# Softmax sums inverted one quarter per run of value products, and the row-maximum transposes three tiles later, in an fp32 attention plus feed-forward kernel

## The chip, the cores and the metric

The kernel runs on one core of one Trainium2 chip. The metric is device time in microseconds (us), the median of the runs shown. Engines: PE is TensorE (PEld its weight loads), DVE is VectorE, ACT is ScalarE, POOL is GpSimd, SP is SyncE, which here only issues DMAs.

## The reference

`x` is 4 x 2048 x 512. After a layer norm, attention with 16 heads of width 32 and a token-shifted feed-forward are both applied to the normed input, and both are added to `x`:

```python
xn = _layernorm(x)
q, k, v = xn @ W_q.T, xn @ W_k.T, xn @ W_v.T          # 16 heads of 32
scores = where(causal, q @ k.T, -inf)                 # per batch and head, 2048 x 2048
ctx = softmax(scores / sqrt(32)) @ v
# xr, xk: each token mixed with the one before it
out = x + (ctx @ W_o.T + b_o) + sigmoid(xr @ W_r.T) * (square(relu(xk @ W_k2.T)) @ W_v2.T)
```

## The kernel before, in words

There are three stages, one after the other: `project_and_ffn` (projections and feed-forward), `attention`, and `project_out`. The change is in `attention`.

**Groups, blocks, steps.** `attention` works through 16 groups (4 batches x 4 sets of 4 heads). A group has four query blocks j = 0 to 3 of 512 rows, and block j needs 4, 8, 12 or 16 key tiles of 128. So a group has 40 steps, one per key tile: block 0 is steps 0 to 3, block 1 steps 4 to 11, block 2 steps 12 to 23, block 3 steps 24 to 39. The code counts steps as `x` or `n`, and a finished block is a unit `u`. Groups go in pairs, one pair per turn of a loop; `PEEL` steps are written out ahead of the loop, so a turn goes from step `PEEL` of an even group to the same step of the next even group. Groups are numbered from 0 here; groups 1, 3, ..., 15 are odd.

**A step.** PE makes four transposed score tiles (`scores_t`, L952, with a triangle of masks L958 on the diagonal), ACT takes their exponentials into `probs` (L815). At every even step PE also runs the value products of the two steps before (`weigh`, into `o_ps`, L967) and the sums of an older pair (`total`, into `s_ps`, L967), which POOL had added up (L790). That run stands between the second and the third score tile of the step.

**Row maxima.** Softmax needs the row maxima ahead of its scores. So between the score tiles PE computes the plain scores a second time, 84 list entries ahead (`ENTRY`; L936 into `scores`), and DVE takes the maxima (L871, and L876 on the diagonal). When a block's maxima are complete, DVE reduces and negates them (L882), PE transposes them (L928, an entry of its own in the list), DVE copies the row out (L863), and SP writes it by four small DMAs (L705) into an extra row of `q_stack`. The scores of a block cannot begin before its row has landed: PE waits for `m_ld[j]` in front of the first score tile of the block. `share_out` decides by a model of costs how many entries follow each of the five pieces of a step.

**End of a block.** ACT copies `o_ps` one step and `s_ps` three steps after the end. DVE inverts the copied sums in four quarters of 128 columns (L898). POOL multiplies (`o_norm`, L797) behind the pair addition of its step, and SP stores the result (L724).

**The order on SP.** SP's queue is one fixed list. In it the store of a finished block stands in front of the row of maxima that comes next:

```python
if u >= 1:
    store_o(g0, u - 1)            # waits for o_norm of the block before
if j < NB - ROWS_AHEAD:
    store_m(sp, g, par, ROWS_AHEAD + j)   # row of block 2 (j = 0) or 3 (j = 1), this group
```

`ROWS_AHEAD` is 2, so at j = 0 the store of the last group's block 3 stands in front of the row of this group's block 2, which PE needs at step 12. (The very first group has no store in front.) Behind the row stands a load of the queries two groups on (`load_q`).

Of the kernel before, what the change touches and what calls it, by code (L numbers as in the profile page):

```python
# [18 lines left out]
NB = T // BLK  # L19
ET = D // P  # L20
TT = BLK // P
# [488 lines left out]
def attention(nc, q_hi, q_lo, k_hi, k_lo, v_all, ctx_t):  # L510
# [8 lines left out]
    STEPS = [TT * (j + 1) for j in range(NB)]  # L519
    S0 = [sum(STEPS[:j]) for j in range(NB)]  # L520
    NSTEP = sum(STEPS)
    NPAIR = NSTEP // 2
    NPR = 5
    NX = 3


    ENTRY = []
    for j in range(NB):
        chunks = [(j, h, r, c) for h in range(HG) for r in range(TT) for c in range(j + 1)]
        ENTRY += chunks[:2 * NX] + ([(j - 1,)] if j else []) + chunks[2 * NX:]  # L530
    ENTRY.append((NB - 1,))
    NENT = len(ENTRY)

# [2 lines left out]
    AHEAD = 84  # L536
    ROWS_AHEAD = sum(len(x) == 1 for x in ENTRY[:AHEAD])

    def share_out():

        LATENCY = 250
        pieces = []
        for n in range(NSTEP):
            j = max(j for j in range(NB) if S0[j] <= n)
            r = n - S0[j] - j * TT
            w = BLK - max(r, 0) * P
            qk = (max(w, 2 * P) + (P if r >= 0 else 0)) / 2.4 + 50
            invert = 870 if 2 <= n - S0[j] <= TT + 1 else 0  # L550
            pieces += [(qk, invert), (qk, 0), (3 * (4 * w / 2.4 + 70) if n % 2 == 0 else 0, 0), (qk, 0), (qk, 0)]
        entries = ENTRY[AHEAD:] + ENTRY[:AHEAD]

        def cost(x):
            return 200 if len(x) == 1 else 30 + (BLK if x[3] < x[0] else (x[2] + 1) * P) / 0.96

        def place(rate, slack):
            out, begun, now, dve, spare, freed, neg = [], 0, 0, 0, 0, [0] * NX, 0
            for own, invert in pieces:
                now += own  # L560
                dve = max(dve, now) + invert if invert else dve
                spare += own * rate - invert
                first = begun
                while begun < NENT and spare >= 0:
                    x = entries[begun]
                    ready = max(freed[-NX] + LATENCY / 2, neg + LATENCY / 2 if len(x) == 1 else 0)
                    if now + slack < ready:
                        break
                    now = max(now, ready)
                    spare -= cost(x)  # L570
                    mm = P / 2.4 if len(x) == 1 else max(BLK if x[3] < x[0] else (x[2] + 1) * P, 2 * P) / 2.4
                    now += mm
                    dve = max(dve, now + LATENCY) + cost(x)
                    freed.append(dve)
                    if x[1:] == (HG - 1, TT - 1, x[0]):
                        neg = dve = dve + 330
                    begun += 1
                out.append((AHEAD + first, AHEAD + begun))
            return out

        for slack in range(0, 1000, 50):
            for percent in range(50, 125):
                out = place(percent / 100, slack)
                if out[-1][1] >= AHEAD + NENT:
                    return out
        return out

    SHARE = share_out()
    NPIECE = len(SHARE) // NSTEP

    def step(x):


        over, n = divmod(x, NSTEP)
        j = max(j for j in range(NB) if S0[j] <= n)
        return over, j, n - S0[j], n

    def unit_ended(x, last):


        over, j, kt, n = step(x)
        return over * NB + j if x >= 0 and kt == STEPS[j] - 1 and not (last and over == 2) else None

    PEEL = 8
    NPAIRS = NG // 2
    PAIR = 2 * NSTEP

# [1 line left out]
    BEFORE = 40  # L611
    PEELED = SHARE[PEEL * NPIECE - 1][1] - BEFORE

    def entries_of(x, last, peeled=False):


        if peeled:
            cuts = [BEFORE + PEELED * k // (PEEL * NPIECE) for k in range(x * NPIECE, (x + 1) * NPIECE + 1)]
            return [[(0, e) for e in range(a, b)] for a, b in zip(cuts, cuts[1:])]
        over, j, kt, n = step(x)  # L620
        pieces = [[(over + p // NENT, p % NENT) for p in range(*SHARE[n * NPIECE + k])] for k in range(NPIECE)]
        return [[x for x in piece if not (last and x[0] >= 2)] for piece in pieces]
# [10 lines left out]
    with ExitStack() as ctx:  # L633
# [48 lines left out]
        with nc.Block() as block:  # L682
# [76 lines left out]
            @block.gpsimd  # L759
            def _(pool):  # L760
                nc.gpsimd.memset(ones[:], 1.0).then_inc(cst, 1)
                nc.gpsimd.memset(ident[:], 1.0).then_inc(cst0, 1)
                nc.gpsimd.memset(tri[:], 0.0).then_inc(cst0, 1)
                nc.gpsimd.memset(ident_b[:], 1.0).then_inc(cst0, 1)
                nc.gpsimd.memset(tri_b[:], 0.0).then_inc(cst0, 1)
                pool.wait_ge(cst0, 4)
                nc.gpsimd.affine_select(out=ident_b[:], in_=ident_b[:], compare_op=ALU.is_equal, fill=0.0, base=0,
                                        pattern=[[-1, P]], channel_multiplier=1).then_inc(cst, 1)
                nc.gpsimd.affine_select(out=tri_b[:], in_=tri_b[:], compare_op=ALU.is_ge, fill=MASKED, base=0,
                                        pattern=[[1, P]], channel_multiplier=-1).then_inc(cst, 1)  # L770
                nc.gpsimd.affine_select(out=ident[:], in_=ident[:], compare_op=ALU.is_equal, fill=0.0, base=0,
                                        pattern=[[-1, P]], channel_multiplier=1).then_inc(cst, 1)
                nc.gpsimd.affine_select(out=tri[:, BLK - P:BLK], in_=tri[:, BLK - P:BLK], compare_op=ALU.is_ge,
                                        fill=MASKED, base=0, pattern=[[-1, P]], channel_multiplier=1).then_inc(cst, 1)
                pool.wait_ge(cst, 5)
                for s in range(2):

                    nc.gpsimd.memset(ks[s][QK_ROWS:QK_ROWS + 1, :, :].bitcast(F32), 1.0).then_inc(one_rows, 1)
                pool.wait_ge(one_rows, 2)

                def at(g0, x, last):
                    over, j, kt, n = step(x)
                    g = g0 + over
                    if n % 2 == 1 and not (last and over == 2):

                        col = max(kt - j * TT, 0) * P
                        pool.wait_ge(ex_done, (g * NSTEP + n + 1) * HG)
                        pool.wait_ge(pv_done, g * NSTEP + n)
                        even, odd = pr[(x - 1) % NPR], pr[x % NPR]
                        nc.gpsimd.tensor_tensor(even[:, :, col:], even[:, :, col:], odd[:, :, col:], ALU.add)\  # L790
                            .then_inc(pair_done, 1)
                    u = unit_ended(x - 7, last)
                    if u is not None:

                        pool.wait_ge(rc_done, (g0 * NB + u + 1) * TT)
                        pool.wait_ge(o_st[u % 2], (g0 * NB + u - u % 2) * 8 + DMA_FIRST)
                        nc.gpsimd.tensor_tensor(o_n[u % 2][:], o_sb[u % 2][:], s_sb[u % 2][:], ALU.mult)\  # L797
                            .then_inc(on_done, 1)

                for x in range(PEEL):  # L800
                    at(0, x, False)
                with pool.Fori(0, NPAIRS - 1) as i:
                    for x in range(PEEL, PAIR + PEEL):
                        at(2 * i, x, False)
                for x in range(PEEL, PAIR + PEEL):
                    at(NG - 2, x, True)

            @block.scalar
            def _(act):
# [28 lines left out]

                for x in range(PEEL):
                    at(0, x, False)  # L840
# [7 lines left out]
            def _(dve):  # L848
# [37 lines left out]
                    take(0, 0, e, first=True)  # L886

                def at(g0, x, last, peeled=False):
                    for piece in entries_of(x, last, peeled):
                        for over, e in piece:  # L890
                            take(g0, over, e, first=peeled)
                    for piece in range(TT):

                        u = unit_ended(x - 3 - piece, last)
                        if u is not None:
                            dve.wait_ge(s_cp, g0 * NB + u + 1)
                            sums = s_sb[u % 2][:, piece * P:(piece + 1) * P]
                            nc.vector.reciprocal(sums, sums).then_inc(rc_done, 1)  # L898

                for x in range(PEEL):  # L900
                    at(0, x, False, peeled=True)
# [304 lines left out]
```

## Time and profile before

| | us |
|---|---|
| median of 3 runs | 3667.04 (3665.07 to 3668.88) |
| the profiled execution, its own time | 3667.66 |
| its span, first to last instruction | 3665.9 |
| PE busy | 3540.4 (97% of the span) |
| DVE busy | 2267.7 (62%) |
| ACT busy | 1726.9 (47%) |
| POOL busy | 1579.1 (43%) |

The profiled execution's own time is the span and 1.8 us around it. Busy time of PE is modelled from the starts of pipelined matmuls, so a full PE may still hold short waits. A wait is put down to the engine whose semaphore came last.

### The profile page before, as it was taken

The numbers are of one execution on the slowest core, as the hardware profiler recorded it, in microseconds if no ns is written. First come the engines' busy times: TensorE is split into PE (matmuls) and PEld (weight loads), VectorE is DVE, ScalarE is ACT, GpSimd is POOL, SyncE is SP. The second block draws the span as 40 slices with busy tenths as digits, with TensorE's granted clock in tenths as the row PEclk, the third lists the DMA queues.
The fourth block names the chain that finished last, engine by engine and source line by source line (L and its number), as shares of the span: only waits on it lengthen the run. The fifth ranks groups of instructions, "written<-read, shape, count | busy, mean of one in ns | idle before, by whom it ended". The sixth has DMA issues, their size and how long they took to land. (4 is left out here: it accounts for less than half of the span.)

```text
span 3665.9 us, 68037 instructions
## 1 busy us (share of the span) xinstructions
PE 3540.4 (97%) x19536; PEld 2163.0 (59%) x19536; DVE 2267.7 (62%) x4925; ACT 1726.9 (47%) x3368; POOL 1579.1 (43%) x597
## 2 busy tenths in 40 slices
PE   7999999999997999999999999999999999999799
PEld 5887887887885554454445445444444545545377
DVE  6545555554554777677677677677777777677122
ACT  4333333333332455555555555555555555555521
POOL 1112212212113356555555555555555555555543
PEclk9999999999997899999999999999999999999899
DMA  4342342343345431231222322322322312300177
GB/s 152 115 127 82 108 132 85 103 133 88 97 133 105 93 79 47 62 79 45 65 64 50 75 54 52 80 47 52 81 51 55 79 48 62 79 10 10 46 269 256
DMA packets 219876, 315.99 MB, mean 86 GB/s; under 512 B 17632, under 2 KB 84192, under 8 KB 219488
## 3 DMA queue, kind: packets, MB, share of 16 engines
q1 hardware_dynamic: 211040, 294.46, 30.9%
q10 hardware_dynamic: 8448, 16.78, 1.2%
q8 instruction: 192, 3.15, 0.4%
q14 instruction: 196, 1.61, 0.2%
HBM read 176.43 MB, written 134.22 MB: 85 GB/s over the span
## 5 line engine op out<-in xcount | busy, mean ns | idle before, releaser
L815 ACT ACTIVATE probs<-scores_t 128x512 f32<-128x512 f32 (+3 forms) x2560 | 1208.3, 541 | 1028.5 <-PE scores_t L958 511.7
L790 POOL TENSOR_TENSOR probs<-probs 128x2048 f32<-128x2048 f32 (+1 forms) x320 | 1183.2, 3697 | 1039.3 <-PE o_ps L967 970.8
L871 DVE TENSOR_REDUCE m_part<-scores 128x1 f32<-128x512 f32 x1536 | 991.9, 680 | 363.7 <-PE scores L936 360.2
L936 PE MATMUL scores<-k_stack,q_stack 96*128 96x512 f32 (+2 forms) x2560 | 959.7, 431 | 35.0 <-DMA v_group<-v_all 18.9
L952 PE MATMUL scores_t<-q_stack,k_stack 97*128 97x512 f32 (+2 forms) x2560 | 912.8, 399 | 39.2 <-issue 20.6
L936 PEld LDWEIGHTS scores<-k_stack,q_stack 96*128 96x128 f32 x2560 | 462.7, 192 | 512.5 <-issue 214.1
L876 DVE CUSTOM_DVE_ANT_0 junk<-scores,tri 128x128 f32<-128x128 f32 (+3 forms) x1024 | 482.9, 484 | 259.6 <-PE scores L936 253.7
L952 PEld LDWEIGHTS scores_t<-q_stack,k_stack 97*128 97x128 f32 x2560 | 483.5, 192 | 154.2 <-ACT probs L815 84.5
L967 PE MATMUL o_ps<-probs,v_group 128*32 128x512 f32 (+3 forms) x5120 | 550.6, 549 | 0.0
L210 POOL TENSOR_TENSOR x_block<-x_block,bias 128x512 f32<-128x512 f32 x68 | 136.9, 2042 | 624.8 <-DVE xn L328 624.8
L464 PE MATMUL ring<-a_hi,w_hi 128*128 128x512 f32 x768 | 305.6, 398 | 9.6 <-DVE a_lo L368 4.7
L967 PE MATMUL s_ps<-probs,ones 128*32 128x512 f32 (+1 forms) x2560 | 307.0, 551 | 0.4 <-POOL probs L790 0.4
L464 PE MATMUL ring<-a_lo,w_hi 128*128 128x512 f32 x768 | 304.5, 397 | 0.0
L464 PE MATMUL ring<-a_hi,w_lo 128*128 128x512 f32 x768 | 304.4, 396 | 0.0
L967 PEld LDWEIGHTS o_ps<-probs,v_group 128*32 128x32 f32 x5120 | 135.6, 111 | 244.6 <-issue 156.3
L898 DVE RECIPROCAL s_sb<-s_sb 128x128 f32<-128x128 f32 x256 | 239.1, 941 | 57.4 <-ACT s_sb L837 56.0
L958 PE MATMUL scores_t<-tri_b,ident_b 128*128 128x128 bf16 x1024 | 239.3, 234 | 0.0
L264 ACT ACTIVATE st_hi<-ring 128x512 fp32r<-128x512 f32 x128 | 76.4, 600 | 313.6 <-PE ring L464 308.9
L464 PE MATMUL ring<-w_hi,b_hi 128*128 128x512 f32 x512 | 208.3, 407 | 2.0 <-DVE st_lo L355 2.0
L221 POOL TENSOR_TENSOR f_out<-f_out,x_block 128x512 f32<-128x512 f32 x64 | 81.9, 1293 | 297.4 <-DVE f_out L438 297.2
L464 PE MATMUL ring<-w_hi,b_lo 128*128 128x512 f32 x512 | 202.5, 395 | 0.0
L464 PE MATMUL ring<-w_lo,b_hi 128*128 128x512 f32 x512 | 202.3, 395 | 0.0
(87 smaller groups left out, 3330.6 us busy)
## 6 DMA issues: line engine op xcount, KB each, us to landing
q_stack<-q_hi SPq DMA_DIRECT2D x128, 256.0 KB, 4.4
k_stack<-k_hi SPq DMA_DIRECT2D x128, 256.0 KB, 5.7
x_block<-in_x SPq DMA_DIRECT2D x17, 1024.0 KB, 6.9
q_hi<-st_hi SPq DMA_DIRECT2D x64, 256.0 KB, 2.6
q_lo<-st_lo SPq DMA_DIRECT2D x64, 256.0 KB, 3.1
k_hi<-st_hi SPq DMA_DIRECT2D x64, 256.0 KB, 3.3
k_lo<-st_lo SPq DMA_DIRECT2D x64, 256.0 KB, 4.0
v_all<-v_st SPq DMA_DIRECT2D x64, 256.0 KB, 2.6
```

What stands on the lines that cost most here:

```text
L210: nc.gpsimd.tensor_tensor(buf[:, t, :], buf[:, t, :], bias[:], ALU.add).then_inc(res_done, 1)
L221: nc.gpsimd.tensor_tensor(f_out[c % 2][:], f_out[c % 2][:], xb[blk % 2][:, t, :], ALU.add).then_inc(part_done, 1)
L464: last = nc.tensor.matmul(out[:], lhs, rhs, start=(k == 0), stop=(k == len(pairs) - 1))
L790: nc.gpsimd.tensor_tensor(even[:, :, col:], even[:, :, col:], odd[:, :, col:], ALU.add)\
L815: nc.scalar.activation(pr[x % NPR][:, h, col:], sT[bank(x * HG + h, PAIR * HG)][:, col:], ACT.Exp, scale=SCALE).then_inc(ex_done, 1)
L871: nc.vector.tensor_reduce(dst, mx[s][:], AX_X, ALU.max).then_inc(mx_freed, 1)
L876: nc.vector.tensor_tensor_reduce(out=junk[s][:, 0:w], in0=mx[s][:, 0:w], in1=tri[:, BLK - w:BLK], scale=1.0, scalar=MASKED, op0=ALU.add, o ...
L898: nc.vector.reciprocal(sums, sums).then_inc(rc_done, 1)
L936: nc.tensor.matmul(dst[:, 0:w], qs[mpar][0:QK_ROWS, h, q0:q0 + P], ks[mpar][0:QK_ROWS, h, c * BLK:c * BLK + w], start=True, stop=True)\
L952: last = nc.tensor.matmul(dst[:, col:], ks[par][0:QK_ROWS + 1, h, kt * P:(kt + 1) * P], qs[par][0:QK_ROWS + 1, h, j * BLK + col:(j + 1) * ...
L958: last = nc.tensor.matmul(dst[:, d:d + P], ident_b[:], tri_b[:], start=False, stop=True, skip_group_check=True)
L967: last = nc.tensor.matmul(dst[h * HD:(h + 1) * HD, col:], lhs[h], pr[x % NPR][:, h, col:], start=(kt == 0), stop=(kt >= STEPS[j] - (1 if d ...
```

## The change

Four things change in `attention`. The transposes of the row maxima move three tiles back in the list `ENTRY`. The four quarter inversions of a block are done 5, 7, 8 and 9 steps after its end, and inside the step, behind the entries of its first two pieces, where they were done 3, 4, 5 and 6 steps after the end, behind all entries of the step. `o_norm` is done 10 steps after the end, where it was 7. `PEEL` goes from 8 to 12, and `share_out` is told of the new places, which gives a new table of entries.

```diff
-        ENTRY += chunks[:2 * NX] + ([(j - 1,)] if j else []) + chunks[2 * NX:]
+        ENTRY += chunks[:3 * NX] + ([(j - 1,)] if j else []) + chunks[3 * NX:]
...
+    INVERT_AT = (5, 7, 8, 9)
...
+        INVERTS = [(S0[j] + STEPS[j] - 1 + d) % NSTEP for j in range(NB) for d in INVERT_AT]
...
-            invert = 870 if 2 <= n - S0[j] <= TT + 1 else 0
-            pieces += [(qk, invert), (qk, 0), (3 * (4 * w / 2.4 + 70) if n % 2 == 0 else 0, 0), (qk, 0), (qk, 0)]
+            invert = 870 if n in INVERTS else 0
+            pieces += [(qk, 0), (qk, 0), (3 * (4 * w / 2.4 + 70) if n % 2 == 0 else 0, invert), (qk, 0), (qk, 0)]
...
-    PEEL = 8
+    PEEL = 12
...
-                    u = unit_ended(x - 7, last)
+                    u = unit_ended(x - 10, last)
                     if u is not None:
...
                         pool.wait_ge(rc_done, (g0 * NB + u + 1) * TT)
...
-                    for piece in entries_of(x, last, peeled):
-                        for over, e in piece:
-                            take(g0, over, e, first=peeled)
+                    entries = entries_of(x, last, peeled)
+                    for over, e in entries[0] + entries[1]:
+                        take(g0, over, e, first=peeled)
                     for piece in range(TT):
...
-                        u = unit_ended(x - 3 - piece, last)
+                        u = unit_ended(x - INVERT_AT[piece], last)
                         if u is not None:
                             dve.wait_ge(s_cp, g0 * NB + u + 1)
                             sums = s_sb[u % 2][:, piece * P:(piece + 1) * P]
                             nc.vector.reciprocal(sums, sums).then_inc(rc_done, 1)
+                    for over, e in entries[2] + entries[3] + entries[4]:
+                        take(g0, over, e, first=peeled)
```

POOL in an odd group, from the addition of steps 4 and 5 to that of steps 8 and 9 (the one of 4x384), before; the numbers in the names are buffers, and `o_norm1` is that of the last group's block 3:

```order
L790 TENSOR_TENSOR probs4<-probs4,probs0 128x2048 [waits pv_done]
L795 ISA
L796 ISA [waits recip_done]
L797 TENSOR_TENSOR o_norm1<-o_sb1,s_sb1 128x512 [waits o_stored1]
L787 ISA
L788 ISA [waits probs_done]
L790 TENSOR_TENSOR probs1<-probs1,probs2 128x2048 [waits pv_done]
L787 ISA
L788 ISA [waits probs_done]
L790 TENSOR_TENSOR probs3<-probs3,probs4 128x4x384 [waits pv_done]
```

The same place after the change (the additions are now L793, `o_norm` L800):

```order
L793 TENSOR_TENSOR probs4<-probs4,probs0 128x2048 [waits pv_done]
L790 ISA
L791 ISA [waits probs_done]
L793 TENSOR_TENSOR probs1<-probs1,probs2 128x2048 [waits pv_done]
L790 ISA
L791 ISA [waits probs_done]
L793 TENSOR_TENSOR probs3<-probs3,probs4 128x4x384 [waits pv_done]
L798 ISA
L799 ISA [waits recip_done]
L800 TENSOR_TENSOR o_norm1<-o_sb1,s_sb1 128x512 [waits o_stored1]
```

`o_norm1` moved behind two further additions, that of steps 6 and 7 and that of steps 8 and 9.

PE in the same group, the last rows of step 11 and the first of step 12, before; `m_loaded2` is the arrival of the row of block 2:

```order
L936 MATMUL scores<-k_stack,q_stack 128x512 [waits chunk_taken]
L950 ISA
L952 MATMUL scores_t<-q_stack,k_stack 128x256 [waits probs_done]
L958 MATMUL scores_t<-tri_b,ident_b 128x128
L924 ISA
L936 MATMUL scores<-k_stack,q_stack 128x512 [waits chunk_taken]
L947 ISA
L950 ISA [waits m_loaded2]
L952 MATMUL scores_t<-q_stack,k_stack 128x512 [waits probs_done]
```

After the change:

```order
L957 MATMUL scores_t<-q_stack,k_stack 128x256 [waits probs_done]
L963 MATMUL scores_t<-tri_b,ident_b 128x128
L955 ISA
L957 MATMUL scores_t<-q_stack,k_stack 128x256 [waits probs_done]
L963 MATMUL scores_t<-tri_b,ident_b 128x128
L952 ISA
L955 ISA [waits m_loaded2]
L957 MATMUL scores_t<-q_stack,k_stack 128x512 [waits probs_done]
```

Step 11 has lost its three entries; step 10 still has four, of which two now stand in front of its value products and two behind, where all four stood behind.

DVE in the same group at step 5, from the copy of the row of block 2 to the end of the step, before:

```order
L863 CAST m_row<-scores 16x128 [waits m_loaded0]
L855 ISA
L871 TENSOR_REDUCE m_part<-scores 128x1 [waits chunk_done]
L855 ISA
L876 ISA junk,m_part<-scores,tri 128x256 [waits chunk_done]
L876 ISA m_part 128x1
L855 ISA
L871 TENSOR_REDUCE m_part<-scores 128x1 [waits chunk_done]
L896 ISA
L898 RECIPROCAL s_sb<-s_sb 128x128 [waits s_copied]
```

After, from the same copy to the inversion in the middle of step 6:

```order
L866 CAST m_row<-scores 16x128 [waits m_loaded0]
L858 ISA
L874 TENSOR_REDUCE m_part<-scores 128x1 [waits chunk_done]
L858 ISA
L874 TENSOR_REDUCE m_part<-scores 128x1 [waits chunk_done]
L858 ISA
L879 ISA junk,m_part<-scores,tri 128x384 [waits chunk_done]
L879 ISA m_part 128x1
L899 ISA
L901 RECIPROCAL s_sb<-s_sb 128x128 [waits s_copied]
```

The inversion left step 5 and stands one step later, where PE is about to begin the value products.

## Rows read from the trace of the kernel before

**Rows 1.** The page: busy time of each engine, share of the span, instructions.

```profile
PE 3540.4 (97%) x19536; PEld 2163.0 (59%) x19536; DVE 2267.7 (62%) x4925; ACT 1726.9 (47%) x3368; POOL 1579.1 (43%) x597
```

**Rows 2.** Group 7: length, busy PE, PEld, DVE, ACT, POOL, granted clock, DMA share, GB/s.

```profile
2203.50:2342.20 138.70, 137.35 (x870) 69.20 (x869) 101.56 (x248) 79.38 (x168) 78.92 (x25) 1.00 0.27 62
```

**Rows 3.** Waits of PE and PEld in group 7: us in total, times, longest.

```profile
PE scores L936 <- DVE m_part L871: 0.6, 1, 0.6
...
PEld scores L936 <- DVE m_part L871: 11.0, 29, 1.0
...
PEld scores L936 <- DVE m_part L876: 4.8, 18, 0.8
```

**Rows 4.** PE's instructions by shape in group 7: busy us, mean ns, idle before.

```profile
L936 PE MATMUL scores<-k_stack,q_stack 96*128 96x512 f32 x112 | 47.0, 452 | 0.0
L952 PE MATMUL scores_t<-q_stack,k_stack 97*128 97x512 f32 x112 | 42.0, 416 | 0.5 <-ACT probs L815 0.4
```

**Rows 5.** Timeline of DVE and PE, step 5 of group 7: start, us, what.

```profile
2221.16 0.94 DVE L898 RECIPROCAL s_sb<-s_sb 128x128 f32<-128x128 f32 x1
...
2222.70 0.68 PE L936 MATMUL scores<-k_stack,q_stack 96*128 96x256 f32 x2 [0.57 <-DVE m_part L871]
```

**Rows 6.** Timeline of POOL in group 7: first `o_norm` at step 6, then step 10.

```profile
2229.51 1.27 POOL L797 TENSOR_TENSOR o_norm<-o_sb,s_sb 128x512 f32<-128x512 f32 x1
...
2238.93 3.46 POOL L790 TENSOR_TENSOR probs<-probs 128x1536 f32<-128x1536 f32 x1 [2.31 <-PE o_ps L967]
2242.35 1.28 POOL L797 TENSOR_TENSOR o_norm<-o_sb,s_sb 128x512 f32<-128x512 f32 x1
```

**Rows 7.** Timeline of SP's queue in the same stretch.

```profile
2230.99 0.38 SPq L724 DMA_DIRECT2D ctx_t<-o_norm  x1
2231.51 2.46 SPq L705 DMA_DIRECT2D q_stack<-m_row  x4
...
2243.82 0.38 SPq L724 DMA_DIRECT2D ctx_t<-o_norm  x1
```

**Rows 8.** Timeline of PE, group 7: value products of step 10, scores of step 12.

```profile
2237.75 1.71 PE L967 MATMUL o_ps<-probs,v_group 128*32 128x512 f32 x16
...
2243.50 0.63 PE L952 MATMUL scores_t<-q_stack,k_stack 97*128 97x512 f32 x2
```

**Rows 9.** The page's fastest kind of DMA: KB each, us from issue to landing.

```profile
part<-f_out SPq DMA_DIRECT2D x64, 256.0 KB, 2.0
```

**Rows 10.** Timeline of PE where the loop returns, between steps 7 and 8 of group 6.

```profile
2084.83 0.49 PE L952 MATMUL scores_t<-q_stack,k_stack 97*128 97x512 f32 x1
2088.61 0.79 PE L952 MATMUL scores_t<-q_stack,k_stack 97*128 97x512 f32 x1 [3.29 <-issue]
```

**Rows 11.** The stretch behind that return, columns as in group 2.

```profile
2088.60:2092.00 3.40, 3.38 (x16) 1.35 (x20) 0.00 (x0) 1.19 (x2) 0.00 (x0) 0.50 0.26 42
```

**Rows 12.** Timeline of SP: the row of block 0, at step 25 of groups 5, 6, 7.

```profile
2008.65 2.44 SPq L705 DMA_DIRECT2D q_stack<-m_row  x4
...
2153.30 2.45 SPq L705 DMA_DIRECT2D q_stack<-m_row  x4
...
2292.04 2.44 SPq L705 DMA_DIRECT2D q_stack<-m_row  x4
```

**Rows 13.** Timeline, group 7: block 3's transpose, its DMAs, PE at steps 22 and 24.

```profile
2277.26 0.27 PE L928 MATMUL scores<-ident,m_neg 128*16 128x128 f32 x1
...
2277.99 2.44 SPq L705 DMA_DIRECT2D q_stack<-m_row  x4
...
2279.12 0.28 PE L952 MATMUL scores_t<-q_stack,k_stack 97*128 97x256 f32 x1
...
2285.78 0.71 PE L952 MATMUL scores_t<-q_stack,k_stack 97*128 97x512 f32 x2
```

**Rows 14.** Group 0, steps 0 to 7 and 8 to 11, columns as in group 2.

```profile
1185.70:1239.70 54.00, 51.09 (x187) 28.61 (x188) 41.74 (x101) 17.52 (x34) 9.31 (x3) 0.66 0.74 141
1239.70:1255.10 15.40, 15.40 (x96) 7.31 (x95) 10.30 (x22) 6.19 (x16) 9.17 (x3) 0.87 0.17 39
```

## The prediction

> **What bounds the kernel now.** I read the page's busy times first: PE is busy for 97% of the span, the next engine, DVE, for 62% [rows 1]. Then one steady stretch. Group 7 of the attention takes 138.7 us, PE is busy for 137.35 of them at full clock, DVE for 101.6, POOL for 78.9 [rows 2]. So PE sets the pace, and a change to DVE or POOL counts only where it makes PE wait, or spares it a wait. Third, PE's own waits in that group. Only 0.6 us of plain idling is put down to DVE, though the weight loads of the plain scores wait 15.8 us for it, most of that behind matmuls still streaming [rows 3]. Last, at each row of maxima that PE waits for I looked at how early it lands, along the chain POOL, SP's queue, the DMAs, PE [rows 6 to 8].
>
> **The inversions on DVE.** There are 16 per group, before and after, 0.94 us each [rows 5], so nothing is saved on DVE itself. What can be saved is PE's wait behind one. At step 5 an inversion ends at 2222.10, a maximum and the copied row of block 2 follow, and PE's next plain score comes 0.57 us late [rows 5]. Behind the first two pieces of an even step the inversion lies beside value products, which take 1.7 us [rows 8]; those at odd steps (7, 11, 19, 31) lack that cover. Besides idling there is stretch: a 512-wide plain score takes 452 ns in the mean, a transposed one 416, and 112 x 36 ns = 4.0 us a group [rows 4]. I take a third of that, 1.4 us, since most plain scores stand far from an inversion, and all of the visible 0.6: 2.0 us a group. The bounds are 0 and 4.6 (all of the stretch and the wait). For 15 groups that is 30 us (0 to 69).
>
> **The transposes.** They stay 16 x 4, at the same 0.27 us. Three entries of distance give DVE more time for the negated maximum; what PE gains there lies in the 2.0 already. The row of block 3 moves from the fourth piece of step 21 to the second of step 22. Before, the transpose comes 8.5 us ahead of step 24 (2277.26 to 2285.78). After, it comes about 0.5 us into step 22, and from there to step 24 are 6.2 us, plus 0.5 for two entries that step 22 gains [rows 13]. The way from transpose to landing is 0.73 us to the first DMA (2277.99), 1.85 to the fourth, and 1.6 for the landing (both worked out below), 4.2 in all. That leaves about 2.5 us, so I charge nothing; if it fails, each us late is 16 us.
>
> **`o_norm`, and what is queued behind it.** This is the term that decides. `o_norm` of the last group's block 3 left POOL's step 6 for step 9. It now stands behind the addition of steps 8 and 9, which cannot start until the first value products of step 10 are done. On SP the store waits for it, and behind that store stands the row of block 2, without which PE cannot begin step 12. Before, the store is issued at 2230.99, the row's first DMA at 2231.51, and PE needs it at 2243.50 [rows 7, 8], so there is ample cover. After, counted from the start of step 10's value products (2237.75): the addition begins 1.18 later and ends at 4.60; `o_norm` takes 1.28 to 5.88, in the very place where block 0's `o_norm` stands now [rows 6]; the store follows at 6.07, the first row DMA at 6.59 (0.52 behind a store), the fourth at 8.44, since four take 2.46 and so come every 0.62 [rows 7].
>
> The landing of these 2 KB pieces has no row. The issue itself takes some 0.57, the quickest kind of the page takes 2.0 for 256 KB [rows 9]; those are my bounds, and I take 1.6, nearer the upper, since a transfer needs more than its issue. So the row is there at 10.0. The Trainium skill ("DMA: Bandwidth & Descriptors", Anatomy of one DMA) has a fixed cost of about 2.0 us per DMA whatever its size, measured for another issuer; by it the row comes 0.4 later and the sum is 6 us higher.
>
> PE would be at step 12 at 5.75 as things stand (2243.50 less 2237.75) [rows 8]. Two entries of step 10 now stand ahead of the value products, which takes 0.46 off that (two scores 0.23 apart at the best), and step 11, left with no entries, saves about 0.2 more, as ACT then sets its pace. So PE arrives at 5.1 and waits 4.9, say 5.0. The bounds are 3.3 (landing 0.57, no shift of the arrival) and 6.0 (landing 2.0, step 11 shorter by all of its three scores). PE executes in order, so nothing else runs meanwhile.
>
> **The clock behind such a wait.** Where the loop returns, PE idles 3.29 us; its next matmul takes 0.79 us instead of 0.49, and the clock granted in the next 3.4 us is 0.50, the 1.2 GHz level [rows 10, 11]. A pair with its return is longer by 5.9 us than the group beside it (144.65 against 138.74 between rows of block 0) [rows 12]. So 3.3 us is idling and 2.6 is slow clock. A wait of 5.0 should cost the same 2.6 on top (bounds 0 and 3.4, the whole of the stretch read), 7.6 together.
>
> The Trainium skill ("TensorE: Matmul & The Clock Gate", Loop structure matters more than you think) speaks against this change in the same way: a loop that leaves the matmuls waiting for a DMA runs them cold afterwards. With its half rate the sum is the one below; were only idling paid, it would be the second rival's.
>
> **Which groups pay.** Fifteen groups have the store ahead of that row, all but group 0. In six of them (2, 4, ..., 12) the loop's return, which costs 5.9 at step 8 now, moves with `PEEL` to step 12 itself, where it lies inside the wait: they pay 7.6 - 5.9 = 1.7. Nine groups (the eight odd ones and group 14, where the loop has ended) pay 7.6. That is 9 x 7.6 + 6 x 1.7 = 68.4 + 10.2 = 78.6 us.
>
> **The start.** Group 0 makes 88 entries in 12 steps where it made 75 in 8 and then 14 in 4. Its twelve steps take 69.4 us, of which DVE is busy for 52 [rows 14]; spreading them should recover a little, 3 us (0 to 9).
>
> **The sum.** 3667.66 (the profiled execution, 0.6 above the median) + 78.6 - 30 - 3 = 3713.3, so 3713 us, 1.2% slower. `load_q` behind the row also comes later by some 13 us, which costs nothing since its data are needed a group later. The last group's tail is not paced by steps and keeps its length.
>
> **The rivals.**
> 1. The new places of the inversions buy nothing: the 15.8 us of waiting [rows 3] stay hidden either way, and empty steps 11 and 21 leave PE waiting for ACT instead. Then 3667.7 + 78.6 = 3746. For it: idling on DVE is only 0.6 us a group.
> 2. The wait comes, but the clock stays up: 9 x 5.0, and 6 x 1.7 since the return keeps its slow clock, 55 - 33 = +22, 3690. Against it: a shorter idle stretch is followed by half clock [rows 10, 11].
> 3. The inversions give their upper bound, 69 us, for instance because most of the stretch in [rows 4] is DVE's: 78.6 - 72 = +7, 3674, no change that can be told.
> 4. Faster: PE does not wait at step 12, because the row arrives in time. It would have to land within 5.1 us of step 10's value products instead of 10.0. That takes POOL's addition starting a whole pair of steps earlier, or PE reaching step 12 that much later. Then only the gains and the return's 5.9 are left: 3667.7 - 33 = 3635. Against it: the addition's releaser is the value product itself [rows 6].
>
> **How the numbers follow.** The forecast has 0.52 (3695 to 3732), rival 1 has 0.18, rival 2 0.14, rival 3 0.10, rival 4 0.06. What a measurement of this kernel can tell from no change is about 0.2%, 7.3 us. Rivals 1 and 2, the forecast and a third of rival 3 are slower: 0.87. The rest of rival 3 is same, 0.07; rival 4 is faster, 0.06. The range for 8 in 10 goes from rival 3 at 3674 to a little above rival 1 at 3746, which takes in a wait at its upper bound: 3674 to 3752.
>
> **What the profile after would show.** `o_norm` of block 3 behind the addition of 128x1536 in each group; SP's store and the four row DMAs near 6 us after step 10's value products; PE's first scores of step 12 with an idle stretch of 4 to 6 us, released by the row, in nine groups; granted clock 0.50 behind it; odd groups longer than 138.7 by 7.6 less 2.0, even ones about as long as before; no idling at step 5; DVE's inversions beside value products. The prediction is wrong if the row lands before step 12, if the clock stays at 1.00 behind the wait, or if groups gain more than 4 us elsewhere.

## The result, and the profile after

The changed kernel takes 3737.13 us (median of 4 runs, 3733.73 to 3740.39). The kernel before takes 3666.19. The ratio is 1.0192, with a 95% interval of 1.0175 to 1.0210. So the change makes the kernel 71 us slower. The forecast was 46 us slower; 3737 lies inside the range of 3674 to 3752.

**The busy times hardly move.** The first lines of the page after; they answer to [rows 1]:

```profile
span 3738.6 us, 68037 instructions
...
PE 3529.8 (94%) x19536; PEld 2173.7 (58%) x19536; DVE 2292.8 (61%) x4925; ACT 1698.5 (45%) x3368; POOL 1578.4 (42%) x597
```

PE does the same 19536 matmuls and is busy for 11 us less, while the span is 73 us longer. So on balance the time went into idling of PE, and the waits show which. These are waits of PE and PEld over the whole kernel after, as in [rows 3]: us in total, times, longest.

```profile
PEld scores_t L957 <- ACT probs L818: 203.3, 644, 0.8
PEld o_ps L972 <- ACT probs L818: 103.4, 336, 0.7
PE scores_t L957 <- DMA q_stack<-m_row: 91.0, 16, 6.5
...
PEld scores L941 <- DVE m_part L874: 62.2, 161, 1.4
PEld scores L941 <- DVE m_part L879: 52.4, 142, 1.9
PE scores_t L957 <- ACT probs L818: 32.2, 129, 0.5
```

The same view of the kernel before, over its whole span:

```profile
PEld scores L936 <- DVE m_part L871: 180.7, 467, 1.6
PEld scores_t L952 <- ACT probs L815: 84.5, 267, 0.8
PEld scores L936 <- DVE m_part L876: 81.0, 287, 1.8
PEld o_ps L967 <- ACT probs L815: 71.0, 245, 0.7
...
PE scores_t L952 <- ACT probs L815: 11.6, 38, 0.5
...
PE scores_t L952 <- DMA q_stack<-m_row: 5.0, 1, 5.0
```

Two things are to be seen. PE now waits 16 times for a row of maxima, where it waited once. And the waits of the weight loads for DVE fall from 262 us to 115, while those for ACT rise from 156 to 307: the new table of entries spares PE the one wait and gives it the other.

**The chain that was forecast is there.** Timeline of group 5 after, at steps 10 to 12: POOL, then SP's queue, then PE. It answers to [rows 6 to 8].

```profile
1969.62 3.46 POOL L793 TENSOR_TENSOR probs<-probs 128x1536 f32<-128x1536 f32 x1 [2.96 <-PE o_ps L972]
1973.03 1.26 POOL L800 TENSOR_TENSOR o_norm<-o_sb,s_sb 128x512 f32<-128x512 f32 x1
...
1974.49 0.38 SPq L727 DMA_DIRECT2D ctx_t<-o_norm  x1
1975.02 2.46 SPq L708 DMA_DIRECT2D q_stack<-m_row  x4
...
1968.44 1.71 PE L972 MATMUL o_ps<-probs,v_group 128*32 128x512 f32 x16
...
1978.64 1.22 PE L957 MATMUL scores_t<-q_stack,k_stack 97*128 97x512 f32 x2 [5.50 <-DMA q_stack<-m_row]
```

Counted from the value products of step 10 (1968.44), the addition begins at 1.18, `o_norm` ends at 5.85, the store is issued at 6.05, the row's first DMA at 6.58, and PE goes on at 10.20, after 5.50 us of idling. Behind it the clock falls. The windows of group 5 and of the 3.4 us behind the wait, columns as in [rows 2]:

```profile
1933.72:2079.58 145.86, 138.04 (x868) 70.51 (x868) 102.87 (x248) 77.29 (x169) 78.90 (x24) 0.96 0.27 59
...
1978.60:1982.00 3.40, 3.36 (x23) 1.81 (x27) 1.55 (x2) 1.29 (x3) 0.59 (x1) 0.50 0.71 163
```

The group is 7 us longer than the 138.70 of [rows 2], and the granted clock behind the wait is 0.50, the 1.2 GHz level, as behind the loop's return in [rows 11].

### The profile page after: what moved, and what is told of

Its sections match the earlier page's. It is cut to its first block and busy times, and to the rows that moved or that the text cites. A ratio compares the mean times of both kernels' runs of the same rounds, so it can differ in the third digit from the quotient of the medians.

```text
span 3738.6 us, 68037 instructions
## 1 busy us (share of the span) xinstructions
PE 3529.8 (94%) x19536; PEld 2173.7 (58%) x19536; DVE 2292.8 (61%) x4925; ACT 1698.5 (45%) x3368; POOL 1578.4 (42%) x597
## 5 line engine op out<-in xcount | busy, mean ns | idle before, releaser
L818 ACT ACTIVATE probs<-scores_t 128x512 f32<-128x512 f32 (+3 forms) x2560 | 1180.4, 551 | 1116.2 <-PE scores_t L957 617.5
L793 POOL TENSOR_TENSOR probs<-probs 128x2048 f32<-128x2048 f32 (+1 forms) x320 | 1182.9, 3696 | 1109.3 <-PE o_ps L972 1109.3
L874 DVE TENSOR_REDUCE m_part<-scores 128x1 f32<-128x512 f32 x1536 | 1006.7, 683 | 430.2 <-PE scores L941 420.2
L957 PE MATMUL scores_t<-q_stack,k_stack 97*128 97x512 f32 (+2 forms) x2560 | 933.5, 409 | 125.5 <-DMA q_stack<-m_row 91.0
L941 PE MATMUL scores<-k_stack,q_stack 96*128 96x512 f32 (+2 forms) x2560 | 923.2, 417 | 31.3 <-DMA v_group<-v_all 19.1
L972 PE MATMUL s_ps<-probs,ones 128*32 128x512 f32 (+1 forms) x2560 | 318.0, 569 | 0.4 <-POOL probs L793 0.4
L464 PE MATMUL ring<-a_hi,w_hi 128*128 128x512 f32 x768 | 305.9, 398 | 10.5 <-DVE a_lo L368 4.7
```

The source lines that it names most:

```text
L464: last = nc.tensor.matmul(out[:], lhs, rhs, start=(k == 0), stop=(k == len(pairs) - 1))
L818: nc.scalar.activation(pr[x % NPR][:, h, col:], sT[bank(x * HG + h, PAIR * HG)][:, col:], ACT.Exp, scale=SCALE).then_inc(ex_done, 1)
L874: nc.vector.tensor_reduce(dst, mx[s][:], AX_X, ALU.max).then_inc(mx_freed, 1)
L941: nc.tensor.matmul(dst[:, 0:w], qs[mpar][0:QK_ROWS, h, q0:q0 + P], ks[mpar][0:QK_ROWS, h, c * BLK:c * BLK + w], start=True, stop=True)\
L957: last = nc.tensor.matmul(dst[:, col:], ks[par][0:QK_ROWS + 1, h, kt * P:(kt + 1) * P], qs[par][0:QK_ROWS + 1, h, j * BLK + col:(j + 1) * ...
L972: last = nc.tensor.matmul(dst[h * HD:(h + 1) * HD, col:], lhs[h], pr[x % NPR][:, h, col:], start=(kt == 0), stop=(kt >= STEPS[j] - (1 if d ...
```

## The experiments

All were timed beside the kernel before; ratios are to it. The lengths of groups and steps below are differences of the starts of PE's first transposed score in each step.

**1. The wait alone.** `norm10_alone` is the kernel before with `PEEL` and `o_norm` changed; inversions, table and transposes stay. `peel12` changes `PEEL` alone.

```diff
-    PEEL = 8
+    PEEL = 12
...
-                    u = unit_ended(x - 7, last)
+                    u = unit_ended(x - 10, last)
```

> The kernel before with only PEEL 12 and the product with the inverted sums ten steps after a block's end; inversions, transposes and the table of entries as before. Theory (that one move makes the whole loss): the wait of 5 us at step 12 and slow clock behind it, 76 us, less 5 us at the start: about 3737 us. Rival (the inversions or the transposes make it): about 3661 us.

> The kernel before with PEEL 12 alone. Theory: the loop's return costs at step 12 what it cost at step 8, and group 0 is shorter by the 5 us seen in the changed kernel's trace: 3661 us. Rival (the return is dearer or cheaper at its new place, or group 0 gains nothing): 3666 us or more, or under 3655 us.

`norm10_alone` takes 3748.37 us, ratio 1.0213 (1.0199 to 1.0227). `peel12` takes 3669.20, ratio 1.0005 (0.9996 to 1.0014): no change. So `PEEL` by itself buys nothing that shows in the time: that expectation missed. `norm10_alone` came out 11 us above its own, which counted on the same 5 us at the start. PE's waits in the two, of the kind that differs, first `norm10_alone`:

```profile
PE scores_t L952 <- DMA q_stack<-m_row: 78.2, 16, 6.3
```

then `peel12`, where the same place idles only at the loop's return:

```profile
PE scores_t L952 <- issue: 21.7, 6, 3.7
```

What follows: `o_norm` ten steps after a block's end costs 3748.4 - 3669.2 = 79 us under the old table, and everything else in the change together gives 3748.4 - 3737.1 = 11 us back. Both figures are rough, since the five runs of `norm10_alone` spread over 12 us; over the attention alone, the traces have 76.8 and 7.7.

**2. The chain cut in two places.** `norm9` is the changed kernel with `o_norm` one step earlier (and the order of the quarter inversions turned round, so that all four are done by then); `rowfirst` issues the row of block 2 ahead of the store on SP.

```diff
-                    u = unit_ended(x - 10, last)
+                    u = unit_ended(x - 9, last)
...
-                    for piece in range(TT):
+                    for piece in reversed(range(TT)):
```

```diff
-                            if u >= 1:
+                            if u >= 1 and j > 0:
                                 store_o(g0, u - 1)
...
-                            if j < NB - ROWS_AHEAD:
+                            if par == 1 and j == 0:
+                                store_m(sp, g, par, ROWS_AHEAD)
+                                store_o(g0, u - 1)
...
+                    if not last:
+                        store_m(sp, g0 + 2, 0, ROWS_AHEAD)
```

> The changed kernel with the product with the inverted sums one step earlier, nine steps after a block's end instead of ten, so that it stands ahead of the addition of steps 8 and 9 on POOL; the four quarters of one step are also inverted in the order of the older block first. Theory (the row of block 2 is queued behind the store, and the store waits for that addition): the row lands ahead of step 12, the idle stretch there and its slow clock are gone in all 15 groups, 9 x 7.4 + 6 x 1.6 = 76 us less than the changed kernel, about 3661 us. Rival (the new table of entries costs the time, and PE would pay it elsewhere): above 3700 us.

> The changed kernel with one change on SP alone: at the head of each group the row of maxima of block 2 is issued ahead of the store of the last group's block 3. POOL, DVE and PE keep the changed order. Theory (SP's fixed order carries the delay from POOL to PE): no wait at step 12, about 3661 us. Rival (the row is made late, by the transposes or by DVE, and not held up on SP): the wait stays, about 3737 us.

`norm9` takes 3661.44 us, ratio 0.9985 (0.9976 to 0.9994), and `rowfirst` 3650.39, ratio 0.9949 (0.9936 to 0.9963). With the chain cut at either place the loss is gone, so it was this chain. Timeline of `rowfirst`, group 5, SP and then PE:

```profile
1932.24 2.46 SPq L708 DMA_DIRECT2D q_stack<-m_row  x4
1953.74 0.38 SPq L727 DMA_DIRECT2D ctx_t<-o_norm  x1
...
1947.64 1.71 PE L980 MATMUL o_ps<-probs,v_group 128*32 128x512 f32 x16
...
1952.16 0.71 PE L965 MATMUL scores_t<-q_stack,k_stack 97*128 97x512 f32 x2
```

The row is issued 20 us ahead of step 12 and the store comes 21.5 us later; nobody waits for the store. PE reaches step 12 at 4.52 after the value products and goes on at once, at full clock. In the eight odd groups steps 11 and 12 take 1.02 + 3.77 us here and 6.67 + 6.11 in the changed kernel, in the mean. The wait thus costs 8.0 us there: 5.65 at step 11 is idling, 2.34 at step 12 is slow clock. In the six even groups that hold the return it costs 2.8 (13.43 against 10.64). Over the whole attention the two kernels differ by 89.6 us.

**3. The slow clock by itself.** `wait_filled` is the changed kernel with 22 matmuls in front of the wait in odd groups. They write a tile of scores that is overwritten right after, so the result stays what it is.

```diff
+                        if j == 2 and over == 1:
+                            pe.wait_ge(ex_done, g0 * (NSTEP * HG) + bank_before(q, PAIR * HG) + 1)
+                            for _ in range(22):
+                                nc.tensor.matmul(dst[:], ks[par][0:QK_ROWS, h, 0:P],
+                                                 qs[par][0:QK_ROWS, h, j * BLK:(j + 1) * BLK], start=True, stop=True)
```

> The changed kernel with 22 extra 512-wide matmuls in front of the wait for the row of block 2, in the eight odd groups only; they write the bank that the step's first scores then overwrite, so the result is the same and PE is kept at work for some 5 us of the wait. Theory (2.9 us of the 8.6 us lost in an odd group is slow clock after the idle stretch): step 12 of the odd groups comes back from 6.63 us to about 3.8 us, 8 x 2.9 = 23 us less, about 3714 us. Rival (step 12 is long because ACT and the weight loads start anew after the stretch): 3737 us, step 12 unchanged.

It takes 3719.64 us, ratio 1.0140 (1.0125 to 1.0156): 17.5 us less than the changed kernel (23 were expected), though PE does 176 matmuls more. Timeline of PE in group 5 of `wait_filled`:

```profile
1965.22 5.23 PE L955 MATMUL scores_t<-q_stack,k_stack 96*128 96x512 f32 x22
1970.95 0.73 PE L962 MATMUL scores_t<-q_stack,k_stack 97*128 97x512 f32 x2 [0.49 <-DMA q_stack<-m_row]
```

and the window behind it:

```profile
1970.90:1974.30 3.40, 3.35 (x30) 1.81 (x31) 1.82 (x3) 1.68 (x3) 1.27 (x1) 1.00 0.75 164
```

The row lands no sooner, step 11 stays as long, but the clock behind it is 1.00 instead of 0.50 and 30 matmuls run in the 3.4 us instead of 23. So the slow clock is a price of its own, 17.5 / 8 = 2.2 us per wait. This settles it against rival 2. The Trainium skill ("TensorE: Matmul & The Clock Gate", Loop structure matters more than you think) says that a wait for a DMA between matmuls leaves them running cold; these two windows agree.

**4. What the inversions and transposes give.** `rowfirst_transp_back` is `rowfirst` with the transposes at their old place; `transp_alone` is `peel12` with them at the new one; `rowfirst_old_table` is `rowfirst` with the old transposes and the old table of entries, so that only the inversions' own places are new.

```diff
-        ENTRY += chunks[:3 * NX] + ([(j - 1,)] if j else []) + chunks[3 * NX:]
+        ENTRY += chunks[:2 * NX] + ([(j - 1,)] if j else []) + chunks[2 * NX:]
```

```diff
-            invert = 870 if n in INVERTS else 0
+            invert = 870 if 2 <= n - S0[j] <= TT + 1 else 0
```

> The version with the row ahead of the store (3650 us), and the transposes of the row maxima back at their old distance; inversions as changed. Theory (most of the 1.5 us that a group gains comes from the inversions' places and the table made for them): 3650 to 3656 us. Rival (it comes from the transposes): about 3670 us.

> The kernel before with PEEL 12 (3669 us alone) and the transposes of the row maxima three tiles later; inversions and the product as before. Theory (most of the gain is the inversions'): 3663 to 3669 us. Rival (it is the transposes'): about 3647 us.

> The version with the row ahead of the store and the transposes at their old distance (3654 us), with the table of entries that the kernel before has; the inversions stay at their new steps in the middle of the step. It parts the inversions' places from the table made for them. Theory (the new places spare PE its waits for DVE, and the new table gives part of that away, since PE's waits for ACT rise from 11.5 to 32.3 us): waits for ACT back to 11.5 us, waits for DVE as in the changed kernel, about 1 us a group less, some 3640 us. Rival (the table makes the gain, and the new places need it): about 3670 us, as with PEEL 12 alone, with DVE's waits at the new places.

They take 3653.92 (0.9960, 0.9947 to 0.9974), 3673.37 (1.0010, 1.0001 to 1.0019) and 3652.38 us (0.9960, 0.9947 to 0.9974). An odd group takes 139.3 us in `peel12`, 139.6 in `transp_alone`, 138.4 in `rowfirst_old_table`, 137.6 in `rowfirst_transp_back` and 137.4 in `rowfirst`. So, against `peel12`, the inversions' places give 0.9 us, the new table 0.8, the transposes 0.2 (none without the rest). `transp_alone` lies above both values expected of it. The inversions' 0.9 is nearly all at step 5, where [rows 5] show the wait: the step takes 2.99 us in `peel12` and 2.19 in `rowfirst_old_table`. The totals of the three `rowfirst` kernels are too close to part; no version came near the 3640 that one theory expected of the old table. The group lengths say why there was so little to win. PE by shape in one odd group, as in [rows 4], first `peel12`:

```profile
L936 PE MATMUL scores<-k_stack,q_stack 96*128 96x512 f32 x112 | 46.9, 451 | 0.3 <-DVE m_part L876 0.3
L952 PE MATMUL scores_t<-q_stack,k_stack 97*128 97x512 f32 x113 | 42.7, 417 | 0.6 <-ACT probs L815 0.4
```

then `rowfirst`:

```profile
L949 PE MATMUL scores<-k_stack,q_stack 96*128 96x512 f32 x112 | 45.5, 437 | 0.2 <-DVE m_part L887 0.2
L965 PE MATMUL scores_t<-q_stack,k_stack 97*128 97x512 f32 x112 | 43.0, 427 | 1.9 <-ACT probs L826 1.8
```

The plain scores shrink by 14 ns each, over a third of the 36 ns by which [rows 4] has them above the transposed ones. But the transposed ones grow by 10 ns, and idling behind ACT by 1.4 us. It is the table that does this. With the old one and the inversions at their new places, in `rowfirst_old_table`, a plain score takes what it took:

```profile
L949 PE MATMUL scores<-k_stack,q_stack 96*128 96x512 f32 x112 | 46.9, 451 | 0.2 <-DVE m_part L887 0.2
```

The weight loads show it too. Waits of PEld in `rowfirst`:

```profile
PEld scores_t L965 <- ACT probs L826: 202.8, 641, 0.8
...
PEld scores L949 <- DVE m_part L882: 69.9, 171, 1.4
```

and in `rowfirst_old_table`:

```profile
PEld scores L949 <- DVE m_part L882: 169.3, 482, 1.4
...
PEld scores_t L965 <- ACT probs L826: 91.1, 292, 0.8
```

**5. Why one step earlier is worth less than the queue's order.** `norm9` lost 11 us to `rowfirst`, all in even groups (146.4 against 143.8), where PE idles longer at the loop's return. `norm9_load_later` is `norm9` with the queries' load of block 0 waiting for step 13, behind the return.

```diff
-    sp.wait_ge(qk_done, g * (NSTEP * HG) + (S0[j] + STEPS[j]) * HG)
+    sp.wait_ge(qk_done, g * (NSTEP * HG) + (14 if j == 0 else S0[j] + STEPS[j]) * HG)
```

> The version with the product at nine steps (3661 us), and the load of block 0's queries for two groups on, three DMAs of 256 KB, issued after step 13 instead of after step 3. Theory (those loads run just when the loop returns at step 12 and make the return idle 6.2 us instead of 3.7): six returns of 2.5 us, 15 us less, about 3647 us. Rival (the return is dearer for another reason): 3661 us.

It takes 3650.96 us, ratio 0.9946 (0.9932 to 0.9959), 10.5 us less than `norm9`. Timeline of group 6 of `norm9`, SP and PE:

```profile
2092.92 0.89 SPq L690 DMA_DIRECT2D q_stack<-q_hi  x2
2094.02 0.32 SPq L690 DMA_DIRECT2D q_stack<-q_lo  x1
...
2100.47 1.22 PE L957 MATMUL scores_t<-q_stack,k_stack 97*128 97x512 f32 x2 [6.23 <-issue]
```

and of `norm9_load_later`:

```profile
2102.36 0.89 SPq L690 DMA_DIRECT2D q_stack<-q_hi  x2
...
2093.22 1.22 PE L957 MATMUL scores_t<-q_stack,k_stack 97*128 97x512 f32 x2 [3.60 <-issue]
```

With the three loads behind the return instead of just ahead of it, the idling falls from 6.23 to 3.60 us. Six returns at 2.5 us are 15 us; 10.5 came. In `rowfirst` the loads stand behind the store and start 2.5 us after PE has stopped (group 6); its six returns idle 3.4 to 3.9 us.

**The best version.** `rowfirst` keeps the whole change and beats both kernels: 3650.39 us, 0.5% faster than before.

## Why the prediction held where it did, and which terms were off

**Right: the chain and its place.** Store at 6.05 (forecast 6.07), first row DMA at 6.58 (6.59), PE on at 10.20 (10.0). The fourth DMA comes 1.89 after the first, at 1976.91, so the landing took 1.73 us, where 1.6 was taken. The Trainium skill ("DMA: Bandwidth & Descriptors", Anatomy of one DMA) has a fixed cost of about 2.0 us, for another issuer; the 1.73 lies between. The clock fell to 0.50 and cost 2.2 to 2.3 us a wait, where 2.6 was taken. Cutting the chain removes the loss. That the 79 us under the old table stand so close to the 78.6 of the sum is luck: by the groups of the traces, the nine that pay in full paid 62 where 68.4 was taken, and the six with the return 14 where 10.2 was. Rival 4 falls with [5.50 <-DMA] above, rival 2 with `wait_filled`. The row of block 3 never made PE wait: 15 of the 16 waits are the row of block 2, and the sixteenth, of 5.0 us, stood in the kernel before too.

**Off: the gain of the inversions, 30 us.** It measured 15.7 over 15 groups: 1.5 in an odd group (138.86 before, 137.36 in `rowfirst`), 0.6 in an even one. The step that failed is the reading of the stretch in [rows 4]. The wait of [rows 5] did go, 0.80 us a group where 0.6 was taken. But with only the inversions' places new a plain score still takes 451 ns, so the stretch was not theirs, and the third of it, 1.4 us a group, did not come from moving them. What shortens the plain scores is the new table, and the prediction charged nothing for where its entries went. They went between other pieces, and there the transposed scores wait for ACT. Rival 1 named ACT too, but at steps 11 and 21; in `rowfirst` the idling that is new stands at steps 5, 7, 13, 17, 29 and 33, 0.2 to 0.7 us each. In even groups part was lost again at step 0, 5.34 against 4.66 us. The table does that too, since `rowfirst_old_table` takes 4.67 there; in group 6 of `rowfirst` PE idles 0.46 us in that step for a maximum of DVE, and why that comes late is open.

**Off: the price of the wait, 78.6 us.** It measured 89.6 (the changed kernel against `rowfirst`). The nine groups that pay in full make 72.7 of it, where 68.4 was taken. "Saves about 0.2" measured 0.71 (1.73 before, 1.02 in `rowfirst`): PE arrives 4.71 after the value products instead of 5.1, and whatever it saves ahead of a row that lands at a fixed time is added to the wait. So the 18.8 us that lie between `peel12` and `rowfirst` shrink to the 11 that lie between `norm10_alone` and the changed kernel. The gain was not only smaller than forecast: some of it fell just ahead of the wait, where it is worth nothing.

The six groups with the return make 16.9, where 10.2 was taken: 2.8 each instead of 1.7. PE's return lies inside the wait, as forecast, but the wait is longer there. Group 6 of the changed kernel, SP and then PE:

```profile
2121.34 0.38 SPq L727 DMA_DIRECT2D ctx_t<-o_norm  x1
2122.23 2.49 SPq L708 DMA_DIRECT2D q_stack<-m_row  x4
...
2125.91 1.21 PE L957 MATMUL scores_t<-q_stack,k_stack 97*128 97x512 f32 x2 [5.94 <-DMA q_stack<-m_row]
```

The row is issued 0.89 us behind the store, against 0.53 in group 5, and PE waits 5.9 to 6.5 us in these six groups. In the kernel SP's own loop returns between that store and that row, which the prediction did not count; no run moves that return, so this cause is read from the kernel and the trace, not tested.

**Off by little.** Group 0 is 5.1 us shorter (168.3 to 163.2) where 3 was taken. It takes 167.2 in `peel12` and 165.6 in `rowfirst_old_table`, so `PEEL` alone gives only about 1 of that. The tail behind the last step, forecast unchanged, is 3.0 us longer, and the stretch ahead of attention 0.8; no cause is shown for either.

**The miss in one sum**, against the profiled execution's 3740.39: +11.0 (wait), +14.3 (inversions), -2.1 (start), +3.8 (outside attention) = 27.0 of the 27.1 us between it and 3713.3. In the total, rival 1's 3746 comes nearer than the forecast's 3713, but not by its mechanism: the moved inversions do spare PE the wait at step 5.

## What to carry to other kernels

Before an instruction is moved later, read what stands behind its consumer in a queue of fixed order: here a store that nobody was waiting for held up a row that PE needed, and swapping two issues turned 2% slower into 0.5% faster. Price such a wait as idling plus the slow clock behind it, and count no gain that falls just ahead of it. When a table spreads work away from one engine's wait, look up which engine is waited for at the new places before counting the gain.

## What the runs showed of the hardware

The loop's return idles PE for 3.2 to 3.9 us in the kernel before, `peel12`, `rowfirst` and `norm9_load_later`, but for 5.6 to 6.4 in `norm9`, where three loads of queries were issued from 1.3 us ahead of it on (group 6). As what ends the idling the trace names only "issue", but its DMA queues show more. Group 6 of `norm9`, the 3.06 us after PE has stopped (2094.24 to 2097.30): packets, MB, share of the 16 DMA engines.

```profile
q1 hardware_dynamic: 302, 0.56, 87.0%
q14 instruction: 2, 0.02, 1.3%
```

Group 6 of `norm9_load_later`, the first 0.79 us after PE has stopped (2089.61 to 2090.40):

```profile
q8 instruction: 1, 0.02, 10.5%
q14 instruction: 2, 0.02, 6.8%
```

Over the six returns, the first 16 KB packet on q8 begins 0.6 to 0.7 us after PE stops in `norm9_load_later`, and 2.5 to 3.2 us after it in `norm9`, while the loads keep the DMA engines busy. PE goes on 2.8 to 3.1 us behind that packet in the one and 3.0 to 3.6 in the other. So most of the longer idling lies ahead of the packet. The Trainium skill ("Runtime: NRT & Kernel Launch", Instruction fetch mechanics) says that a taken branch out of the prefetched window must fetch its target by DMA first. The packets agree; that q8 is the queue of PE's own instructions is inferred from this timing, as no view names its engine.

And PE had the full clock behind a wait, 1.00 instead of 0.50, when 22 matmuls that nobody needs filled it: 17.5 us were won by doing more work.
